# Routing tables from 16-bit parts, early expert loads and a later adjacency product in a graph network with experts

## The edit

In both routes the counts (`both`, `upto`) and the one-hot matrices are bf16 instead of f32; a node's number is split into the offset of its tile, which GpSimd multiplies into the first half of `named`, and its row in the tile, which ScalarE multiplies into the second half, and a last product joins the two halves. A bf16 product is one matrix instruction, where the f32 product is two in the trace. The rings of three become buffers for all five rounds, `named` and `in_place` in the storage of `sumT`. The expert of each block is found by a product early in the table's loop. In r0 SyncE then loads the weights of the first four blocks and the rows of `b2` while the table is still being built, and e0's first four gathers take their indices straight from the table. In the sparse products GpSimd multiplies before it adds, one ScalarE operation moves ahead, and the adjacency product and its store run one step later.

```diff
-                hot = sb(tag + "hot", [P, 2, T, E], F32, c)
-                both = sb(tag + "both", [P, E, T + 1], F32, c)
-                upto = sb(tag + "upto", [P, E, T + 1], F32, c)
+                both = sb(tag + "both", [P, E, T + 1], BF16, c)
+                upto = sb(tag + "upto", [P, E, T + 1], BF16, c)
+                ones_b = sb(tag + "ones_b", [P, P], BF16, c)
+                before_b = sb(tag + "before_b", [P, P], BF16, c)
...
-                in_block = sb(tag + "in_block", [P, 3, TU, 2, NB], F32, c)
-                in_place = sb(tag + "in_place", [P, 3, TU, 2, P], F32, c)
-                named = sb(tag + "named", [P, 3, TU, 2, NB], F32, c)
+                PARTS = 2 * NB
+                in_block = sb(tag + "in_block", [P, IT, TU, 2, NB], BF16, c)
...
+                named = in_sums(IT * TU, 2, PARTS, dt=BF16)
+                in_place = in_sums(IT * TU, 2, P, dt=BF16)
+                hot, tmp = in_sums(2, T, E), in_sums(2, T, E)
+                join_rows = sb(tag + "join_rows", [PARTS, NB], F32, c)
...
+                            beside(sp)
+                        if ahead:
+                            ahead.load(sp, s_expert)
...
+                    nc.gpsimd.tensor_scalar(join_rows[:], ident[0:PARTS, 0:NB], 2.0 if of_probs else 1.0, None, ALU.mult)
...
+                    nc.gpsimd.tensor_copy(ones_b[:], ones[:])
+                    nc.gpsimd.tensor_copy(before_b[:], before[:]).then_inc(s_c, 1)
+                    nc.gpsimd.tensor_tensor(join_rows[:], join_rows[:], ident[0:PARTS, NB:PARTS], ALU.add).then_inc(s_join, 1)
+                    for i in range(IT):
+                        ts_ = slice(i * TU, (i + 1) * TU)
+                        pool.wait_ge(s_block, i + 1)
+                        nc.gpsimd.tensor_tensor(named[:, ts_, :, 0:NB], in_block[:, i],
+                                                win_off[:, ts_].unsqueeze(2).unsqueeze(2).to_broadcast([P, TU, 2, NB]), ALU.mult).then_inc(s_tiles, 1)
...
+                    pe.wait_ge(s_c, 2)
                     pe.wait_ge(s_upto, 1)
-                    nc.tensor.matmul(ps_t[:, 0:E], ones[:], upto[:, :, T], start=True, stop=True).then_inc(s_total, 1)
-                    nc.tensor.matmul(ps_a[:, 0:TE], ones[:], upto[:, :, 0:T], start=True, stop=False)
+                    nc.tensor.matmul(ps_t[:, 0:E], ones_b[:], upto[:, :, T], start=True, stop=True).then_inc(s_total, 1)
+                    nc.tensor.matmul(ps_a[:, 0:TE], ones_b[:], upto[:, :, 0:T], start=True, stop=False)
                     pe.wait_ge(s_h, 1)
-                    nc.tensor.matmul(ps_a[:, 0:TE], before[:], both[:, :, 1:T + 1], start=False, stop=True).then_inc(s_p, 1)
+                    nc.tensor.matmul(ps_a[:, 0:TE], before_b[:], both[:, :, 1:T + 1], start=False, stop=True).then_inc(s_p, 1)
+                    pe.wait_ge(s_past, 1)
+                    nc.tensor.matmul(ps_t[0:1, P:P + NB], ones[0:E, 0:1], past_end[:], start=True, stop=True).then_inc(s_before, 1)
                     for i in range(IT):
-                        pe.wait_ge(s_named, i + 1)
+                        pe.wait_ge(s_rows, i + 1)
+                        pe.wait_ge(s_tiles, i + 1)
                         pe.wait_ge(s_place, i + 1)
-                        for u in range(TU):
+                        for t in range(i * TU, (i + 1) * TU):
                             for k in range(2):
-                                last = nc.tensor.matmul(ps_n[0:NB, 0:P], named[:, i % RING, u, k, :], in_place[:, i % RING, u, k, :],
-                                                        start=(i == u == k == 0), stop=(i == IT - 1 and u == TU - 1 and k == 1))
+                                last = nc.tensor.matmul(ps_n[0:PARTS, 0:P], named[:, t, k, :], in_place[:, t, k, :],
+                                                        start=(t == k == 0), stop=(t == T - 1 and k == 1))
                         last.then_inc(s_mm, 1)
                     pe.wait_ge(s_tok, 1)
-                    nc.tensor.transpose(ps_c[:, 0:NB], tok_f[:], ident[0:NB, 0:NB]).then_inc(s_turned, 1)
...
+                    nc.tensor.matmul(ps_c[:, 0:NB], tok_f[:], join_rows[:], start=True, stop=True).then_inc(s_turned, 1)
...
+                        ts_ = slice(i * TU, (i + 1) * TU)
                         act.wait_ge(s_block, i + 1)
...
+                        if of_probs:
+                            for k in range(2):
+                                last = nc.scalar.activation(named[:, ts_, k, NB:PARTS], in_block[:, i, :, k], ACT.Copy, scale=place_1[:, 0, k:k + 1])
+                        else:
+                            last = nc.scalar.activation(named[:, ts_, :, NB:PARTS], in_block[:, i], ACT.Copy, scale=row_1[:, 0:1])
+                        last.then_inc(s_rows, 1)
...
-                    link(nc.vector.tensor_tensor(start[:], end[:], cnt[:], ALU.subtract))
+                    nc.vector.tensor_tensor(start[:], end[:], cnt[:], ALU.subtract)
+                    link(nc.vector.tensor_tensor(end_diag[:], end[0:E, :], ident[0:E, 0:E], ALU.mult))
+                    link(nc.vector.tensor_reduce(end_col[:], end_diag[:], AX_X, ALU.add))
+                    nc.vector.tensor_scalar(past_end[:], iota_bk[0:E, :], float(P), end_col[:, 0:1], ALU.mult, ALU.is_ge).then_inc(s_past, 1)
...
+                    def blocks_of(i):
+                        ts_ = slice(i * TU, (i + 1) * TU)
+                        nc.vector.tensor_tensor(in_block[:, i], iota_bk[:].unsqueeze(1).unsqueeze(1).to_broadcast([P, TU, 2, NB]),
+                                                part[:, 0, ts_, :].unsqueeze(3).to_broadcast([P, TU, 2, NB]), ALU.is_equal).then_inc(s_block, 1)
+                    blocks_of(0)
                     for i in range(IT):
                         ts_ = slice(i * TU, (i + 1) * TU)
-                        if i >= RING:
-                            dve.wait_ge(s_named, i + 1 - RING)
-                        nc.vector.tensor_tensor(in_block[:, i % RING], iota_bk[:].unsqueeze(1).unsqueeze(1).to_broadcast([P, TU, 2, NB]),
-                                                part[:, 0, ts_, :].unsqueeze(3).to_broadcast([P, TU, 2, NB]), ALU.is_equal).then_inc(s_block, 1)
-                        if i >= RING:
-                            dve.wait_ge(s_mm, i + 1 - RING)
-                        nc.vector.tensor_tensor(in_place[:, i % RING], iota_w[:].unsqueeze(1).unsqueeze(1).to_broadcast([P, TU, 2, P]),
+                        if i + 1 < IT:
+                            blocks_of(i + 1)
+                        nc.vector.tensor_tensor(in_place[:, ts_], iota_w[:].unsqueeze(1).unsqueeze(1).to_broadcast([P, TU, 2, P]),
                                                 part[:, 1, ts_, :].unsqueeze(3).to_broadcast([P, TU, 2, P]), ALU.is_equal).then_inc(s_place, 1)
-                    link(nc.vector.tensor_scalar(blk_f[:], iota_bk[0:1, :], float(P), None, ALU.mult))
-                    link(nc.vector.tensor_tensor(blk_ge[:], blk_f[:].unsqueeze(2).to_broadcast([1, NB, E]),
-                                                 end[0:1, :].unsqueeze(1).to_broadcast([1, NB, E]), ALU.is_ge))
-                    link(nc.vector.tensor_reduce(blk_f[:], blk_ge[:], AX_X, ALU.add))
-                    nc.vector.tensor_scalar(block_expert[:, 0:NB], blk_f[:], float(E - 1), None, ALU.min)
+                        if i == 0:
+                            dve.wait_ge(s_before, 1)
+                            nc.vector.tensor_scalar(block_expert[:, 0:NB], ps_t[0:1, P:P + NB], float(E - 1), None, ALU.min).then_inc(s_expert, 1)
...
+        class FirstBlocks:
...
+            def load_block(self, sp, s, e):
+                sp.dma_start(self.W1[:, s, :, :], self.w1[ds(e, 1), :, :].rearrange("a (k p) f -> p (a k) f", p=P)).then_inc(self.w1_in[s], 16)
+                sp.dma_start(self.W2[:, s, :, :], self.w2[ds(e, 1), :, :].rearrange("a (j p) d -> p (a j) d", p=P)).then_inc(self.w2_in[s], 16)
+            def load(self, sp, expert_ready):
+                sp.dma_start(self.b2_rows[:, 0:self.E, :], self.b2.rearrange("(a e) d -> a e d", a=1).to_broadcast([P, self.E, D])).then_inc(self.b2_in, 16)
+                sp.wait_ge(expert_ready, 1)
+                for s in range(BLOCKS):
+                    e = sp.value_load(block_expert[0:1, s:s + 1], min_val=0, max_val=self.E - 1)
+                    self.load_block(sp, s, e)
...
+                rows_in = ahead.rows_in if ahead else [held_sem(f"{tag}rows_in{s}") for s in range(BU)]
+                w1_in, w2_in = (ahead.w1_in, ahead.w2_in) if ahead else (None, None)
...
                             b = i * BU + s
+                            if first:
+                                continue
                             e = expert_of(sp, b)
-                            if not first:
-                                sp.wait_ge(mm1, b + 1 - BU)
...
-                            if not first:
...
+                            sp.wait_ge(mm2, b + 1 - BU)
...
-                            if not first:
```

(116 more changed lines are left out.)

14 lines of the change are left out of this document (5 added, 9 removed).

## The program it belongs to

```python
def _L0_ffn_ref(x, gate_w, gate_b, w1, b1, w2, b2, gamma, beta):   # 16 experts, F = 512
    topk_vals, topk_idx = jax.lax.top_k(x @ gate_w + gate_b, 2)
    topk_w = jax.nn.softmax(topk_vals, axis=-1)
    h = jax.nn.relu(jnp.einsum('bsh,ehf->bsef', x, w1) + b1)
    expert_out = jnp.einsum('bsef,efh->bseh', h, w2) + b2
    sel = jnp.take_along_axis(expert_out, topk_idx[:, :, :, None], axis=2)
    y = x + jnp.sum(topk_w[..., None] * sel, axis=2)
    ...                                          # layer norm of y
def _L1_gnn_ref(feat, W_self, W_neigh, src, dst):
    h_sparse = _maxk(feat @ W_neigh, 32)         # 32 largest of each row
    summed = jax.ops.segment_sum(h_sparse[src], dst, num_segments=n)
    return feat @ W_self + summed / jnp.maximum(deg, 1.0)[:, None]
# layer 1's experts (8 of them, top 2 of a softmax, gelu) follow
x = x + _L0_gnn_ref(...); x = x + _L0_ffn_ref(...)
x = x + _L1_gnn_ref(...); x = x + _L1_ffn_ref(...)
```

## Baseline

| what | value |
|---|---|
| time, median of three runs | 1455.38 us (1448.03 to 1459.93) |
| profiled execution, its span | 1453.03 us, 1451.1 us |
| r0, first work to the table's copy | 491.2 to 518.7 us |
| e0, 560 to 760 us: TensorE busy, granted clock | 200.00 of 200.00 us, 1.00 |
| sparse products, 790 to 955 us: VectorE busy | 136.02 of 165.00 us |
| r1, first work to the table's copy | 1234.3 to 1266.7 us |
| r0, VectorE's wait for the count products | 1.90 us |

### Its profile

How to read it: one execution, slowest core, us unless ns; L and a number is a source line. 1 busy time by engine, 2 the same in 40 slices (tenths; PEclk the granted TensorE clock), 3 DMA queues, 4 the chain that set the end, 5 groups by cost and what they waited for, 6 DMA issues and landing times. The chain is left out here.

```text
span 1451.1 us, 27138 instructions
## 1 busy us (share of the span) xinstructions
PE 1122.3 (77%) x7229; PEld 958.2 (66%) x7230; DVE 793.1 (55%) x2652; ACT 417.9 (29%) x1306; POOL 763.9 (53%) x844
## 2 busy tenths in 40 slices
PE   1589888888997369999993677748888897488780
PEld 1578888888887269999993333327767786386660
DVE  7467788878656621111113899837766334733325
ACT  3201122221123224444443555440000001344330
POOL 6777777777500042222224677457657772077770
PEclk9889999999998589999997899955579895699995
DMA  6655555555400069999994223153333442433237
GB/s 192 178 142 137 135 141 154 140 143 135 109 12 15 12 220 347 356 350 351 344 346 130 69 89 91 47 165 109 99 88 113 115 118 70 132 114 97 94 97 269
DMA packets 186770, 220.01 MB, mean 152 GB/s; under 512 B 69104, under 2 KB 148504, under 8 KB 186383
## 3 DMA queue, kind: packets, MB, share of 16 engines
q1 hardware_dynamic: 148240, 125.81, 26.9%
q0 software_dynamic: 32352, 87.30, 20.7%
q10 hardware_dynamic: 6046, 5.40, 1.2%
HBM read 187.33 MB, written 32.19 MB: 151 GB/s over the span
## 5 line engine op out<-in xcount | busy, mean ns | idle before, releaser
L774 POOL DMA_INDIRECT O0G<-n_rows,src_tab x260 | 268.8, 1034 | 90.0 <-issue 88.2
L774 POOL DMA_INDIRECT O1G<-sparse_rows,src_tab x188 | 179.7, 956 | 81.5 <-issue 62.8
L1891 POOL DMA_INDIRECT e0xs<-token_rows,e0idx x64 | 60.5, 946 | 194.6 <-ACT e0idx L1978 192.6
L793 PE MATMUL O0ps_sums<-O0OH,O0G 128*128 128x80 f32 x1040 | 137.3, 289 | 16.0 <-DMA O0G<-n_rows,src_tab 14.8
L2032 DVE TENSOR_TENSOR e0ys<-e0ps_y,NR 128x256 f32<-128x256 f32 x64 | 27.2, 424 | 221.3 <-PE e0ps_y L1950 221.3
L793 PEld LDWEIGHTS O0ps_sums<-O0OH,O0G 128*128 128x128 f32 x1040 | 130.2, 204 | 20.9 <-issue 12.2
L793 PEld LDWEIGHTS O1ps_sums<-O1OH,O1G 128*128 128x128 f32 x752 | 118.3, 244 | 17.9 <-issue 15.6
L1936 PE MATMUL e0ps_h<-e0xT,e0W 128*128 128x128 f32 x1024 | 127.4, 279 | 2.0 <-DMA e0W<-in_L_ffn_w 2.0
L793 PE MATMUL O1ps_sums<-O1OH,O1G 128*128 128x80 f32 x752 | 118.6, 327 | 13.1 <-DMA O1G<-sparse_rows,src_tab 6.7
L1936 PEld LDWEIGHTS e0ps_h<-e0xT,e0W 128*128 128x128 f32 x1024 | 122.0, 195 | 2.3 <-DMA e0W<-in_L_ffn_w 2.3
L1950 PE MATMUL e0ps_y<-e0W,e0hidT 128*128 128x256 f32 x512 | 121.3, 380 | 0.0
(11 more groups left out here) (372 smaller groups left out, 2406.9 us busy)
## 6 DMA issues: line engine op xcount, KB each, us to landing
e0W<-in_L_ffn_w SPq DMA_DIRECT2D x128, 512.0 KB, 5.9
O0EA<-in_edge_attr SPq DMA_DIRECT2D x97, 128.0 KB, 2.7
expert_out<-e0ys SPq DMA_DIRECT2D x64, 128.0 KB, 5.2
O0G<-n_rows,src_tab POOLq DMA_INDIRECT x260
e1W_all<-in_L_ffn_w SPq DMA_DIRECT2D x16, 256.0 KB, 6.0
n_rows<-NR SPq DMA_DIRECT2D x5, 640.0 KB
token_rows<-O0N SPq DMA_DIRECT2D x25, 128.0 KB, 2.4
m0own<-token_rows SPq DMA_DIRECT2D x25, 128.0 KB, 2.2
```

Of the source, the lines that this page charges most:

```text
L774: pool.indirect_dma_start(out=self.G[:, s, k, :], out_offset=None, in_=self.rows_dram, in_offset=bass.IndirectOffsetOnAxis(ap=src_tab[:, g ...
L793: last = nc.tensor.matmul(self.ps[o % 2][0:rows.shape[1], half * P:half * P + WINDOW], rows, self.OH[:, h, k, 0:WINDOW], start=(k == 0), s ...
L1891: pool.indirect_dma_start(out=xs[:, s, :], out_offset=None, in_=token_dram, in_offset=bass.IndirectOffsetOnAxis(ap=idx[:, s:s + 1], axis=0 ...
```

## Forecast, written ahead of the run

Stages run one after another, so the change counts where it shortens one. Savings of 15 us, less about half of 17 us for GpSimd's multiplies, were taken as near 8 us: 1447 us, range 1437 to 1457.

## Measured

Slower: a run takes 1.3% more time than it did.

The changed kernel takes 1470.71 us (1464.8 to 1477.61), the kernel before 1453.01 us (1447.55 to 1459.93) beside it: slower by a ratio of 1.0126, 95% interval 1.010 to 1.0153. The profiled execution took 1475.05 us, its span is 1473.3 us.

What follows compares the result with a forecast made beforehand.

Steps and rivals of the forecast that it cites:

- e0: Stage from its first gather to the sparse products' first gather; forecast 6 to 7 us off its start, weights being there.
- The forecast's own terms: Whole kernel: savings in r0, r1 and e0 sum to 15 us; about half of 17 us is lost to GpSimd's multiplies.
- The step that failed: Sparse products: VectorE has hardly any idle time, so the later product and GpSimd's order give about nothing.
- The routes: Stages r0 and r1: products as 50 single passes; 4 to 5 us off r0 and some 3.7 us off r1.
- GpSimd's new multiply: Each round of r0 and r1: estimated 1.8 us, ten times, 17 us in all, about half of it lost.
- the 1 us from the counts: r0: a shorter wait for the counts saves about 1 us, within the 4 to 5 us.
- The early loads: e0's start: weights already there, blocks 1 and 2 no longer wait for theirs; 6 to 7 us off, and kept.
- One reading under the forecast: e0's start before the change: the first hidden product starts at 529.78 us and waits for weights.
- The stated way to the slower side: Routes: all GpSimd multiplies and VectorE compares exclude each other, both grow 4 to 5 us; time ends at 1458 us.
- the 1.8 us estimated for a multiply: Routes: one GpSimd multiply on 640 elements, estimated from 0.73 us on 256 elements.

## Looking back

### Why the prediction was wrong

The forecast was 1447 us, a gain of 8, in a range that ended at 1457. Measured: 1470.71 against 1453.01 us, a loss of 17.7. (The forecast's own terms, 15 us less half of 17, come to a gain of 6.5 rather than 8; that slip does not change the outcome.)

**The step that failed: that the later adjacency product and the new orders in the sparse products give about nothing.** The stage went from 173.3 to 189.5 us, and this is the main cause of the outcome. The premise held: VectorE has hardly any idle time in a step (before, from 835 to 870 us, it was busy for 31.93 of 35 us). What was drawn from it did not. A pacing engine with no idle time gains nothing from help elsewhere, but it loses as soon as another engine falls behind its slack, which was 0.89 us in a step of the kernel before.

Two edits did that together. Without the other edits, the later product alone left the stage at 174.8 us in its profiled execution and the moved ScalarE operation (the deviation of the mixed rows) alone at 175.1 us; both together made it 187.1 us and the kernel 1467.94 us. The changed kernel with only the ScalarE operation put back took 1457.9 us.

With the later product TensorE no longer waits 1.3 us for GpSimd's multiply, and its idle time moves into one piece of about 2 us ahead of the dense product, behind which the granted clock falls from the 2.4 GHz level in some steps. Over 80 us of steady steps it was 0.91 with the later product alone, and 1.00 with the moved operation alone. The four instructions of a slow dense product take 2.5 to 3.8 us instead of 1.98. With the later product alone that costs little: in a step at full clock the dense result lies ready 1.3 us before VectorE comes to it, and VectorE waits at most 0.7 us in a slow steady step. The moved operation waits for VectorE's statistics ahead of the copy of the turned rows, so that this copy starts 1.9 instead of 1.1 us behind VectorE's first maximum of a tile, and the result is ready only 0.5 us ahead. A slow step then costs 1.1 to 1.6 us: steps of 5.97 us become steps of about 7.5. VectorE's wait for the dense result grew from 4.7 to 20.0 us over the stage.

That the clock is a link of the chain was shown by adding work: two more products in TensorE's gap of the changed kernel brought the granted clock in the steady steps back to 1.00, the dense product to 1.98 us in every one of them, the stage to 175.8 us and the kernel to 1454.61 us. Why the clock falls behind some gaps of 2.04 us and not behind others stays open, and so does what the stage's last 2.4 us belong to, from 187.1 us with the two edits to 189.5 us with all of the change.

**The routes: right in the mechanism, mis-sized.** The forecast was 4 to 5 us off r0 and 3.7 us off r1 before GpSimd's new multiply, of which half of 17 us was to be lost. r0 grew by 2.2 us and r1 by 1.0 us. The products themselves went as said: in r0 they end 1.37 us behind the last compare, where they ended 4.44 us behind it. But GpSimd's multiply and VectorE's compares of two tensors did exclude each other, and a round went from 2.14 to 3.20 us. The five rounds of compares took 16.1 instead of 10.8 us in r0 and 15.0 instead of 10.9 in r1, a loss of 9.4 us where the forecast had set down about 8.5. "SBUF — State Buffer" of the Trainium skill, in the section "SBUF: two separate sides", calls the port pair of VectorE and GpSimd an exclusive lock for the whole instruction, against VectorE operations with two inputs in that memory while the GpSimd operation reads it. The round agrees with it: 1.48 and 0.81 us of compares, and about 0.9 us between them.

With the multiply on ScalarE the round was 2.14 us again, and r0 to the table's copy took 25.7 us, against 27.5 before and 30.0 after. That is 1.7 us below the kernel before where 4 to 5 were forecast. For one thing the last product there waits for ScalarE, and the products end 2.26 us behind the last compare. For another, the 1 us from the counts did not come: VectorE's wait of 1.90 us for them went, but the step that adds the two one-hot matrices takes 1.93 instead of 0.91 us and three small steps were added, so that from r0's start to its first compare 11.2 us pass, as against 11.3. GpSimd is not what makes that step longer, as in r1 it grows from 0.56 to 1.05 us while GpSimd is idle. The step now writes 16-bit values; whether that is the reason was not tested.

**The early loads: right in the size of the shift, but partly given back.** The forecast was 6 to 7 us off e0, as the first blocks would no longer wait for their weights. The first hidden product came 4.6 us earlier behind the first gather, and the third block's 7.3 us (12.8 instead of 20.1 us). One reading under the forecast was off: in the kernel before, the first hidden product did not wait for weights by the trace. It stood behind the turn of the second block's rows, for which TensorE waited 2.94 us; the second block's product waited 2.04 us for weights. Those rows were turned 7.5 us after their gather was issued, and 2.9 us after it in the changed kernel, where the first weights are loaded ahead. That the loads had held up the rows fits this, but was not tested apart.

e0 kept 3.0 us. GpSimd clears the sums' storage behind the first four gathers for 8.43 us, before as after. Before, TensorE was still at the first blocks in that time; now the fifth gather, 9.55 us behind the fourth, waits for the clearing, and TensorE waits 2.53 us for the fifth block's rows. With the clearing at the end of the stage (and the multiply on ScalarE, in another stage) e0 took 249.8 us, 7.9 us less than before.

**The stated way to the slower side** was full exclusion in the routes, with 1458 us. The exclusion came, but it cost about 1 us a round (3.20 against 2.14), not the 1.8 us estimated for a multiply, and the shorter end of the table gave part of it back. It was the wrong place for the loss: the routes cost 3.2 us in all, the sparse products 16.2 us.

### What to carry to other kernels

When a pipeline is reordered, ask of each engine off the path how much slack its result has before the pacing engine asks for it, and whether its idle time comes in small pieces or in one. Taking a short wait from TensorE can gather its idle time into one gap, behind which it runs slower: here a wait of 1.3 us was taken away, a gap of about 2 us was left, and the granted clock of the steady steps fell from 1.00 to 0.91. A few products that nobody reads, 1.03 us a step, were then worth more than the time they took. An operation that waits for the pacing engine does not belong ahead of one that the pacing engine waits for. And a wait that disappears (here for the first rows and weights) uncovers the next work in that place (here an 8.43 us clearing).

### What the runs showed that was not expected

- Two edits that cost 1.5 us (the later product) and 1.8 us (the moved ScalarE operation) of the stage apart, in one profiled execution each, cost 13.8 us together. By the ratios of the whole kernel's times it was some 4.5 and 2.0 us apart and 14.2 us together.
- Added work made the changed kernel faster: four more TensorE instructions, 1.03 us, in each step of the sparse products took 13.7 us off the stage.
- A slower clock by itself cost little in the stage: with the later product alone a dense instruction took 720 ns instead of 657, and the stage grew by 1.5 us. That is the fastest of ten executions; their median was 0.31% (some 4.5 us) above the kernel before.
